# Two units per step of the drain, half of each by GpSimd, and residuals and selections moved back

## The edit

Units in the drain may be normalised two per step, GpSimd takes three of the six tiles of each (before: mostly one), VectorE three of each unit of the last block; the residual of every group is a product on TensorE again, copied out by ScalarE, all selections are built by VectorE, and the last blocks have 4, 4, 3, 3, 3 units in place of 6, 4, 3, 2, 2. The drain has 152 - 131 = 21 steps in place of 25.

```diff
--- before.py
+++ after.py
@@ -95,7 +95,7 @@
             AGG[u] = max(AGG.get(u - 1, -1) + 1, batch[-1] + 4)
     blocks = []
     at = 0
-    for size in [RB] * 20 + [4, 3, 2, 2]:
+    for size in [RB] * 19 + [4, 4, 3, 3, 3]:
         blocks.append(range(at, at + size))
         at += size
     assert at == NU
@@ -103,26 +103,15 @@
     NORM = {}
     for block in blocks:
         for u in block:
-            NORM[u] = max(NORM.get(u - 1, -1) + 1, AGG[block[-1]] + 3)
+            last = NORM.get(u - 1, -1)
+            room = last >= NU and NORM[u - 2] < last
+            NORM[u] = max(last + (0 if room else 1), AGG[block[-1]] + 3)
     STEPS = NORM[TAIL] + 2
-
-    def shared(u):
-        return u != TAIL and AGG[u] >= NU + 1
-
-    def added(n):
-        return n % UG == UG - 1 and shared(n // UG)
-
-    def copies(n):
-        return len([g for g in range(n) if not added(g)])
-
-    def additions(n):
-        return len([g for g in range(n) if added(g)])
-
-    def pool_selects(u):
-        return UW // 2 if shared(u) else 0
+    norms_at = {}
+    for u, t in NORM.items():
+        norms_at.setdefault(t, []).append(u)
 
     agg_at = {t: u for u, t in AGG.items()}
-    norm_at = {t: u for u, t in NORM.items()}
     COLS = {batch[-1] + (2 if k < len(batches) - 1 else 4): k for k, batch in enumerate(batches)}
     rows_from = {batch[-1] + 1: k for k, batch in enumerate(batches)}
     rstd_from = {AGG[block[-1]] + 2: j for j, block in enumerate(blocks)}
@@ -356,8 +345,6 @@
         select_ready = sem("select_ready")
         y_ps = sem("y_ps")
         y_sb = sem("y_sb")
-        y_added = sem("y_added")
-        select_p = sem("select_p")
         stats_done = sem("stats_done")
         finish_step = sem("finish_step")
         FINISHSTEPS = 5
@@ -705,14 +692,14 @@
                                            in1=verdict[:, 1:2], op0=ALU.is_equal, op1=ALU.mult).then_inc(verdict_ready, 1)
 
         def v_norms(u):
-            return 0 if u == TAIL else 3 if u in blocks[-1] else 2 if u in blocks[-2] else 0
+            if u not in blocks[-1]:
+                return 0
+            return 1 if u == TAIL else 3
 
         def p_norms(u):
-            if u == TAIL:
-                return 1
-            if NORM[u] < NU:
+            if NORM[u] < NU or u == TAIL:
                 return 0
-            return 3 if NORM[u] <= NU + 1 else 2 if u in blocks[-1] or u in blocks[-2] else 1
+            return 1 if u in blocks[-1] else 3
 
         def normed_by_v(u):
             return len([n for n in range(u + 1) if v_norms(n)])
@@ -748,8 +735,8 @@
 
         def fast_sync(sp):
             for t in range(STEPS):
-                if t - 1 in norm_at:
-                    store(sp, norm_at[t - 1])
+                for u in norms_at.get(t - 1, []):
+                    store(sp, u)
                 if XR <= t + LOADS < NU:
                     load_x(sp, t + LOADS)
                 if t + RR < NU:
@@ -796,29 +783,14 @@
                 for w in range(windows(u)):
                     gather(pool, u, w)
             for t in range(NU, STEPS):
-                if t + 1 in agg_at:
-                    pool_select(pool, agg_at[t + 1])
-                if t in norm_at and p_norms(norm_at[t]):
-                    pool_norm(pool, norm_at[t])
-
-        def pool_select(pool, u):
-            k = batch_of[u]
-            for w in range(windows(u) - pool_selects(u), windows(u)):
-                if w == windows(u) - pool_selects(u):
-                    pool.wait_ge(w_ready, k + 1)
-                    pool.wait_ge(y_ps, UG * (u - SR + 1))
-                g, j = UG * u + w // 2, w % 2
-                at = UW * (u - batches[k][0]) + w
-                ins = nc.gpsimd.tensor_scalar(select[:, u % SR, w, :], node_iota[:, 1:2 * P + 1], rel_cols[:, g, j:j + 1],
-                                              w_cols[:, k % 4, at:at + 1], ALU.is_equal, ALU.mult)
-                if w == windows(u) - 1:
-                    ins.then_inc(select_p, 1)
+                for u in norms_at.get(t, []):
+                    if p_norms(u):
+                        pool_norm(pool, u)
 
         def pool_norm(pool, u):
             j = block_of[u]
             pool.wait_ge(rstd_ready, j + 1)
-            pool.wait_ge(y_sb, copies(UG * u + groups(u)))
-            at_least(pool, y_added, additions(UG * u + groups(u)))
+            pool.wait_ge(y_sb, UG * u + groups(u))
             last = tiles(u) - v_norms(u)
             for k in range(last - p_norms(u), last):
                 at = UT * (u - blocks[j][0]) + k
@@ -1016,28 +988,23 @@
             at = UW * (u - batches[k][0]) + w
             ins = nc.vector.tensor_scalar(select[:, u % SR, w, :], node_iota[:, 1:2 * P + 1], rel_cols[:, g, j:j + 1],
                                           w_cols[:, k % 4, at:at + 1], ALU.is_equal, ALU.mult)
-            if w == windows(u) - pool_selects(u) - 1:
+            if w == windows(u) - 1:
                 ins.then_inc(select_ready, 1)
 
         def pe_agg(pe, u, i):
             n = UG * u + i
             bank = y_bank[n % 3]
             last_tile = group_tiles(u) - 1
-            at_least(pe, y_sb, copies(n - 2))
-            at_least(pe, y_added, additions(n - 2))
+            at_least(pe, y_sb, n - 2)
             if i == 0:
                 pe.wait_ge(select_ready, u + 1)
-            if i == 1 and pool_selects(u):
-                pe.wait_ge(select_p, len([a for a in range(u + 1) if pool_selects(a)]))
-            if not added(n):
-                nc.tensor.matmul(bank[:, 0:group_tiles(u) * D], ident[:, :],
-                                 x_tiles(u, GT * i, group_tiles(u)).rearrange("p k d -> p (k d)"), start=True, stop=False)
+            nc.tensor.matmul(bank[:, 0:group_tiles(u) * D], ident[:, :],
+                             x_tiles(u, GT * i, group_tiles(u)).rearrange("p k d -> p (k d)"), start=True, stop=False)
             for m, j in ((0, 0), (1, 0), (1, 1), (2, 1)):
                 if m > last_tile:
                     continue
                 last = nc.tensor.matmul(bank[:, m * D:(m + 1) * D], select[:, u % SR, 2 * i + j, (m - j) * P:(m - j + 1) * P],
-                                        zs_ring[:, u % ZR, 2 * i + j, 0:D], start=added(n) and (m, j) != (1, 1),
-                                        stop=(m == last_tile and j == 1) or (added(n) and (m, j) != (1, 0)))
+                                        zs_ring[:, u % ZR, 2 * i + j, 0:D], start=False, stop=(m == last_tile and j == 1))
             last.then_inc(y_ps, 1)
 
         def act_y(act, u, i):
@@ -1046,20 +1013,10 @@
             nc.scalar.activation(x_tiles(u, GT * i, group_tiles(u)).rearrange("p k d -> p (k d)"),
                                  y_bank[n % 3][:, 0:group_tiles(u) * D], ACT.Copy).then_inc(y_sb, 1)
 
-        def dve_add(v, u, i):
-            n = UG * u + i
-            at = x_tiles(u, GT * i, group_tiles(u)).rearrange("p k d -> p (k d)")
-            v.wait_ge(y_ps, n + 1)
-            nc.vector.tensor_tensor(at, y_bank[n % 3][:, 0:group_tiles(u) * D], at, ALU.add).then_inc(y_added, 1)
-
         def dve_stats(v, u, k):
             j = block_of[u]
             if k % GT == 0:
-                n = UG * u + k // GT
-                if added(n):
-                    v.wait_ge(y_added, additions(n + 1))
-                else:
-                    v.wait_ge(y_sb, copies(n + 1))
+                v.wait_ge(y_sb, UG * u + k // GT + 1)
             ins = nc.vector.bn_stats(bn6[:, j % 2, UT * (u - blocks[j][0]) + k, :], x_tiles(u, k).rearrange("p k d -> p (k d)"))
             if k == tiles(u) - 1:
                 ins.then_inc(stats_done, 1)
@@ -1113,8 +1070,7 @@
             j = block_of[u]
             if k == 0:
                 act.wait_ge(rstd_ready, j + 1)
-                act.wait_ge(y_sb, copies(UG * u + groups(u)))
-                at_least(act, y_added, additions(UG * u + groups(u)))
+                act.wait_ge(y_sb, UG * u + groups(u))
             at = UT * (u - blocks[j][0]) + k
             tile = x_tiles(u, k).rearrange("p k d -> p (k d)")
             ins = nc.scalar.activation(tile, tile, ACT.Identity, scale=rstd[:, j % 3, at:at + 1],
@@ -1154,28 +1110,26 @@
 
         def fast_scalar(act):
             for t in range(STEPS):
-                u, n = agg_at.get(t), norm_at.get(t)
-                norms = tiles(n) - v_norms(n) - p_norms(n) if n is not None else 0
+                u = agg_at.get(t)
+                norms = [(n, k) for n in norms_at.get(t, []) for k in range(tiles(n) - v_norms(n) - p_norms(n))]
                 if t < NU:
                     act_src(act, t)
-                if t >= NU and t in rstd_from:
-                    act_root(act, rstd_from[t])
-                for k in range(0, min(norms, 2)):
+                for n, k in norms[0:2]:
                     act_norm(act, n, k)
                 if 0 <= t - 1 < NU:
                     for i in range(groups(t - 1)):
                         act_zs(act, t - 1, i)
```

(21 more changed lines are left out.)

## What the kernel has to compute

```python
z_node = x @ Wn.T;  z_edge = edge_attr @ We.T
logits = z_node[src] @ a_src + z_node[dst] @ a_dst + z_edge @ a_e
e = leaky_relu(logits, 0.2)
ex = exp(e - segment_max(e, dst)[dst])
alpha = ex / where(segment_sum(ex, dst)[dst] == 0, 1, segment_sum(ex, dst)[dst])
h = segment_sum(alpha[:, None] * z_node[src], dst)
y = x + h
out = (y - mean(y)) / sqrt(var(y) + 1e-5)      # per node, 128 features
```

## The kernel as it stood

| | |
|---|---|
| time, median of 3 (lowest to highest) | 804.13 us (802.96 to 805.91) |
| profiled execution | 802.15 us, span 800.3 us |
| TensorE (matmul) busy | 680.2 us, 85% of the span |
| VectorE busy | 720.1 us, 90% |
| ScalarE busy | 569.3 us, 71% |
| GpSimd busy | 588.3 us, 74% |
| chain that ended last | VectorE 37%, TensorE 22%, GpSimd 21%, issue 10%, ScalarE 5%, DMA 3% |
| HBM traffic | 213 GB/s over the span |

### Its profile

One profiled execution on the slowest core, in us unless ns is written; L12 is line 12 of the kernel. 1 busy time (PEld: TensorE's weight loads), 2 busy tenths in 40 slices (PEclk: granted clock), 3 DMA queues, 4 the chain that ended last, 5 costly groups with the idle time before them and its releaser, 6 DMA issues.

```text
span 800.3 us, 18779 instructions
## 1 busy us (share of the span) xinstructions
PE 680.2 (85%) x5432; PEld 595.1 (74%) x5432; DVE 720.1 (90%) x3659; ACT 569.3 (71%) x1480; POOL 588.3 (74%) x616
## 2 busy tenths in 40 slices
PE   5965435899899999999999999999999999989880
PEld 5954434788787888788888888888888878778770
DVE  4579961899999999999999999999999999999993
ACT  2222221347888888888888889889789789787786
POOL 3687777777777777777777777777777777775981
PEclk9997575799999999999999999999999999999995
DMA  7698939734788898788789788889788889773346
GB/s 245 226 293 249 260 83 249 183 80 120 214 252 228 227 239 239 222 239 248 213 243 254 205 244 246 217 241 251 214 237 252 219 231 255 212 201 105 116 133 189
DMA packets 246692, 171.55 MB, mean 214 GB/s; under 512 B 16687, under 2 KB 236204, under 8 KB 246556
## 3 DMA queue, kind: packets, MB, share of 16 engines
q1 hardware_dynamic: 228588, 130.66, 57.5%
q0 software_dynamic: 17424, 35.73, 17.7%
q10 hardware_dynamic: 576, 3.93, 1.5%
HBM read 117.88 MB, written 52.79 MB: 213 GB/s over the span
## 4 chain that ended last, share of the span: by engine, by line
DVE 37%; PE 22%; POOL 21%; issue 10%; ACT 5%; DMA 3%; ACTq 0%; DVEq 0%; POOLq 0%
POOL src_rows L401 18%; DVE select L1017 11%; PE y_bank L1038 8%; DVE bn L1063 8%; PE y_bank L1033 6%; DVE junk L867 6%; DVE match L898 3%; ACT x_ring L1120 3%; PE z_bank L849 3%; PE t_bank L834 2%; POOL x_ring L455 2%; PE row_bank L914 2%; DMA src_rows<-in_x,src_cols 1%; ACT zs_ring L857 1%; DVE x_ring L1053 1%
## 5 line engine op out<-in xcount | busy, mean ns | idle before, releaser
L401 POOL DMA_INDIRECT src_rows<-in_x,src_cols x522 | 511.2, 979 | 159.8 <-issue 157.3
L1038 PEld LDWEIGHTS y_bank<-zs_ring,select 128*128 128x128 f32 x2086 | 271.9, 192 | 65.5 <-issue 0.6
L1120 ACT ACTIVATE x_ring<-x_ring,shift,rstd 128x128 f32<-128x128 f32 x743 | 320.3, 485 | 0.0
L1038 PE MATMUL y_bank<-zs_ring,select 128*128 128x128 f32 x2086 | 272.6, 275 | 0.0
L1033 PE MATMUL y_bank<-x_ring,ident 128*128 128x384 f32 x492 | 204.9, 498 | 22.1 <-DVE select L1017 16.2
L1063 DVE BATCH_NORM_STATS2 bn<-x_ring 128x6 f32<-128x128 f32 x780 | 217.7, 283 | 4.7 <-ACT x_ring L1046 4.2
L867 DVE CUSTOM_DVE_ANT_0 junk<-x_ring,v_dst_row 128x128 bf16<-128x128 f32 x780 | 215.0, 280 | 2.8 <-issue 1.1
L1017 DVE TENSOR_SCALAR select<-node_iota,rel_cols,w_cols 128x256 f32<-128x256 f32 x494 | 206.7, 418 | 0.0
L1046 ACT ACTIVATE x_ring<-y_bank 128x384 f32<-128x384 f32 x246 | 119.3, 485 | 85.5 <-PE y_bank L1038 84.9
L849 PE MATMUL z_bank<-wn_v,src_t 128*128 128x129 f32 x1044 | 149.3, 290 | 0.0
L849 PEld LDWEIGHTS z_bank<-wn_v,src_t 128*128 128x128 f32 x1044 | 138.1, 206 | 0.1
(11 more groups left out here) (145 smaller groups left out, 340.9 us busy)
## 6 DMA issues: line engine op xcount, KB each, us to landing
x_ring<-in_x SPq DMA_DIRECT2D x130, 384.0 KB
out<-x_ring SPq DMA_DIRECT2D x130, 384.0 KB, 3.8
rel_bc<-rel_rows SPq DMA_DIRECT2D x130, 128.0 KB
x_ring<-in_edge_attr SPq DMA_DIRECT2D x9, 960.0 KB, 5.6
src_rows<-in_x,src_cols POOLq DMA_INDIRECT x522
x_ring<-in_edge_attr ACTq DMA_DIRECT2D x4, 960.0 KB, 5.2
rows_ring<-window_rows SPq DMA_DIRECT2D x9, 48.4 KB
window_rows<-x_ring SPq DMA_DIRECT2D x2, 195.0 KB, 4.9
```

The lines of the kernel that those rows point to most:

```text
L401: pool.indirect_dma_start(out=src_rows[:, u % GR, w, :], out_offset=None, in_=x[:, :], in_offset=bass.IndirectOffsetOnAxis(ap=src_cols[:, ...
L1038: last = nc.tensor.matmul(bank[:, m * D:(m + 1) * D], select[:, u % SR, 2 * i + j, (m - j) * P:(m - j + 1) * P], zs_ring[:, u % ZR, 2 * i ...
L1120: ins = nc.scalar.activation(tile, tile, ACT.Identity, scale=rstd[:, j % 3, at:at + 1], bias=shift[:, j % 3, at:at + 1])
```

## On the chip

Change in run time: -0.67%.

The changed kernel takes 799.07 us (median of 4, 798.59 to 799.75) against 803.88 us of the kernel before (median of 4, 802.96 to 805.91): ratio 0.9933, 95% interval 0.9914 to 0.9952, so 0.7% faster. That lies in the range of 798.5 to 807 us, but the forecast of 802.8 us, a change of under half a per cent, was wrong: the kernel is faster, clear of the noise and by more than that. Run once more, beside another kernel, it took 797.22 us against 803.61 us, ratio 0.9930 (0.9905 to 0.9955).

A forecast was written before the change was run, and what follows sets the result against it. VectorE was taken to set the aggregation's pace, TensorE almost binding too. Statistics, scale and shift, normalisations and stores gave 787 + 2.9 + 2.1 + 7.5 = 799.5 us against 800.3 in the profile; expected time 802.8 us, range 798.5 to 807.

The forecast's parts named there:

- slower aggregation: In the drain: VectorE, the engine that binds, gets +2 us; TensorE goes from 32.4 to about 41.5 us, almost binding.
- the last statistics 2.8 us later: End of the aggregation: last statistics 2.5 to 3.5 us later, at about 787 instead of 784.2 us.
- 7.5 us from the last normalisation to the end: Final stores of both last units and the tail: 6.4 us as before, plus 1.2 us for one more issue.
- 0.65 us for a residual: TensorE's residual product of 14 more groups: 0.88 us each, 0.2 estimated over the next product, so 0.65 each, 9 us.
- 2.1 us of normalisations after the shift: After the last scale and shift: about 2.1 us of normalisations remain, as ScalarE's backlog of about 8 us disappears.
- the time to the last shift: After the last statistics: scale and shift take 2.9 us, as from 784.24 to 787.14 in the kernel before.
- The way to the other side: In the aggregation: TensorE and VectorE wait in turn, ScalarE's second copy late; a step costs 0.5 us more, time 809 us.

## Afterwards

### Why the prediction was wrong

It said: the normalisations win some 5 us at the end, a slower aggregation and the later stores take nearly all of it back, and the time stays within half a per cent. It was 0.7% faster (799.07 against 803.88 us). The mechanism of the gain was right; two terms of what was set against it were too large: the last statistics 2.8 us later (measured 1.1 us later), and 7.5 us from the last normalisation to the end (measured 4.85 us).

In what follows, the drain is the end of the kernel in which no new unit comes in; its start is VectorE's last comparison of rows, at 730.76 us in the profile before and at 733.50 us after, and it lasts 69.5 and 64.1 us.

**The main cause.** After the last scale and shift were ready, the kernel before took 7.3 us more until ScalarE had ended its normalisations; the changed kernel takes 2.1 us. These 5.2 us are nearly the whole gain in the drain, 5.4 us; the last statistics, 1.1 us later, are paid for by a scale and a shift that take 0.35 us less and by stores that end 1.0 us sooner. Of the twenty normalisations in a row that ScalarE had to do before, fifteen belonged to units whose shift had been ready for 8 us: they stood behind the units before them, of which one was taken per step. The gain needs three things, and a kernel without each was measured. With GpSimd taking one tile in place of three, ScalarE's copies out of PSUM stood behind its normalisations, and the kernel took 805.86 us. With one unit per step in place of two, units whose scales had long been ready still waited for their step, and it took 801.98 us. With half of the selections left on GpSimd and the second residual on VectorE, GpSimd was busy 39.00 of 39.00 us, TensorE waited 9.8 us for its selections, and it took 805.49 us. The moves back alone (all selections on VectorE, all residuals on TensorE) gave nothing, 804.55 us against 803.83 us, which is not clear of the noise. So the half with the normalisations loses 1.7 us alone, the half with the moves back at most little, and the two together win 4.8 us (6.4 us when measured again): moving the selections makes the room on GpSimd that the other half uses. Whether the residuals had to move too was not tested. The old block sizes in the changed kernel made no difference (797.91 against 797.22 us).

**The slower aggregation: right in size, half right in cause.** The prediction took VectorE as the engine that binds, put 2 us more on it, and brought TensorE from 32.4 to about 41.5 us, almost binding. VectorE did not get more: over the drain it was busy 54.0 us in place of 55.2. TensorE, at the 0.65 us for a residual that was estimated, was busy for the whole 39.00 us and is the chain from 744.38 us on, at 1.54 us a group. The last product began 51.6 us after the start of the drain in place of 49.5: 2.1 us later. With the moves back alone it began after 51.5 us, so these 2 us are theirs.

**The first term that was too large: the last statistics 2.8 us later.** Counted from the drain's start they were 1.1 us later. The prediction added what the aggregation loses and left out that the way from the last product to the sums gets shorter once ScalarE is less late. From the product's start to the sums it was 3.97 us before (780.27 to 784.24) and 3.05 us after (785.08 to 788.13); ScalarE began its copy of the tail 1.7 us after the end of the products before (781.61 to 783.33) and 0.9 us after them now (786.35 to 787.21). That the prediction read an absolute time, 787 us, from one profile did not make the miss, since the start of that profile's drain can be taken off it; but such a time is worth little by itself: the drains of eight profiles of this program, with the same code ahead of them, began anywhere from 730.8 to 735.6 us.

**The second: 7.5 us from the last normalisation to the end.** It was 4.85 us. I counted 6.4 us of the kernel before from the start of the last normalisation, though its duration was already in the sum (5.9 us from its end), and then added 1.2 us for one more store. A store of a unit takes 0.37 us to issue, typically; 1.2 us, which I had in mind, is the slowest of the last seven in the kernel before. That slow one stood right ahead of the tail's two stores, so it was in the 5.9 us already; after the change the store in its place took 0.42 us, and the first of the tail's two 0.83 us in place of 1.25. These two make the 1.0 us by which the end got shorter. What makes an issue long stays open.

**Right:** 2.1 us of normalisations after the shift (measured 2.1), and nearly the time to the last shift (2.9, measured 2.55). The terms together gave a drain of 799.5 - 730.8 = 68.7 us against 64.1 us measured: 1.6 us of the difference are from the statistics, 0.35 us from the scale and shift, 2.65 us from the stores.

**The way to the other side** was that TensorE and VectorE wait for each other behind ScalarE's second copy. With GpSimd's share at three tiles, ScalarE was not late during the aggregation (it waited for TensorE's products 11.0 us in total between 736 and 792 us). With one tile its copies were late: VectorE's statistics waited 7.0 us for them, and it cost about 7 us. The danger was real, and the share of GpSimd is what kept it away.

### What to carry to other kernels

In a software pipeline that runs dry, look at what each engine still has to do when the last input of the last stage is ready, and ask of each piece when it could have begun; here fifteen of twenty had had their input for 8 us. Such a backlog is the price of the schedule and of the shares, and a busy share over the whole stretch does not show it. Work moved between engines is to be judged together with what it makes room for: here one half lost 1.7 us alone, the other won nothing, and together they win 4.8 us. Compare such small gains from a common instruction of the last stage on, because the executions differed by up to 5 us before it.

### What the runs showed of the hardware

- VectorE's selections averaged 438 ns between 742 and 781 us before, where GpSimd was busy 34.45 of 39.00 us, mostly with selections of its own. They averaged 403 ns after, where it was busy 20.73 of 39.00, and 398 ns with the moves back alone, where it was busy 9.38 of 44.00. GpSimd's normalisation of a 128x128 tile had a median of 531 ns after, beside VectorE's selections and statistics (745 to 784 us), and 448 ns from 784 to 788 us, where VectorE had only statistics left and was busy 1.93 of 4.00 us. But before, eleven of them between GpSimd's own selections had a median of 445 ns beside a VectorE that was busy 38.07 of 39.00 us. The Trainium skill, "SBUF — State Buffer", section "Who interferes with whom", says that VectorE in a two-port mode and GpSimd exclude each other from a shared pair of ports. The small slowing on both sides agrees in direction; no run here isolates it, or shows in which mode VectorE ran.
- GpSimd needed 1.27 us for a selection of 128x256 which VectorE builds in about 0.4 us, but 0.44 to 0.53 us for a normalisation which takes ScalarE 0.48 us alone and 0.39 us each in a run (7.79 us for 20). Of the two kinds of work, the normalisations are the ones to give it.
- TensorE kept 1.54 us per group from 752.94 us on, for 32 us, with no gap in the chain, at the full granted clock (1.00, the 2.4 GHz level).
- The time before the drain varied by up to 4.8 us between eight profiles of kernels with the same code there, the drain itself by 0.1 us between two profiles of the changed kernel, the only kernel that was profiled twice. What makes the first vary stays open.
